# A pair's scales brought to their partitions in two transfers, one for each head, instead of one

### Which function is being tuned?

```python
s = sigmoid(x @ Ws)                          # 8 gates per token
vals, idx = top_k(s, 3)                      # the three largest stay, the others are 0
scores = zeros_like(s).at[bi, ti, idx].set(vals)
attn = softmax(einsum('bhid,bhjd->bhij', q * DH ** -0.5, k))
out  = einsum('bhij,bhjd->bhid', attn, v)    # H = 8 heads of 64
proj = einsum('bhtd,hde->bhte', out, Wo) + bo[None, :, None, :]
return einsum('bhte,bth->bte', proj, scores)
```

### What does the change do?

The transfer of a pair's scales is issued as two, one for each head: each reads one row of 512 scales 64 times onto 64 partitions. The semaphore that counts their arrival goes up by 32 for a pair instead of 16, and the two waits on it are changed with it.

```diff
                 if k >= 2:
-                    sp.wait_ge(scale_t_ready[p % 2], 16 * (k // 2))
+                    sp.wait_ge(scale_t_ready[p % 2], 32 * (k // 2))
...
                 if k >= 2:
                     sp.wait_ge(heads_scaled, k - 1)
-                src = scale_rows[p % 2]
-                sp.dma_start(scale_t[:, p % 2, :], bass.AP(src.tensor, src.offset, [[T, 2], [0, FD], [1, T]]))\
-                    .then_inc(scale_t_ready[p % 2], 16)
+                for a, own in enumerate((LOW, HIGH)):
+                    src = scale_rows[p % 2, a]
+                    sp.dma_start(scale_t[own, p % 2, :], bass.AP(src.tensor, src.offset, [[0, FD], [1, T]]))\
+                        .then_inc(scale_t_ready[p % 2], 16)
...
             def out_step(n, p):
                 dve.wait_ge(heads_ready, n * NP + (p + 1))
-                dve.wait_ge(scale_t_ready[p % 2], 16 * ((n * NP + p) // 2 + 1))
+                dve.wait_ge(scale_t_ready[p % 2], 32 * ((n * NP + p) // 2 + 1))
```

### What did one profiled run look like?

How to read it: one execution, slowest core, us unless ns; L and a number is a source line. 1 busy time by engine, 2 the same in 40 slices (tenths; PEclk the granted TensorE clock), 3 DMA queues, 4 the chain that set the end, 5 groups by cost and what they waited for, 6 DMA issues and landing times.

```text
span 1244.0 us, 18006 instructions
## 1 busy us (share of the span) xinstructions
PE 1089.9 (88%) x6156; PEld 757.3 (61%) x6156; DVE 851.6 (68%) x1734; ACT 814.5 (65%) x1941; POOL 428.6 (34%) x338
## 2 busy tenths in 40 slices
PE   3369898989989898998989899898989989898987
PEld 2346575656647565665757576575666667565655
DVE  7896978879696887965756565674756666564542
ACT  4157676667666766767766676676667676774753
POOL 7775839476583938601002010100201001010000
PEclk8589999999999999999999999999999999999998
DMA  4023333343334324333333333424332432433340
GB/s 118 0 60 88 96 91 85 87 100 85 86 88 99 89 73 102 90 86 85 88 91 80 94 79 93 100 71 102 95 91 77 105 89 74 108 93 93 85 105 26
DMA packets 72810, 107.12 MB, mean 86 GB/s; under 512 B 16118, under 2 KB 23310, under 8 KB 72718
## 3 DMA queue, kind: packets, MB, share of 16 engines
q1 hardware_dynamic: 72718, 105.96, 34.0%
HBM read 20.19 MB, written 2.36 MB: 18 GB/s over the span
## 4 chain that ended last, share of the span: by engine, by line
PE 39%; DMA 17%; DVE 15%; SPq 12%; ACT 7%; POOL 6%; issue 4%; DVEq 0%; POOLq 0%; ACTq 0%
DMA scale_t<-scale_rows 14%; PE heads_out L1699 8%; PE turned L1684 7%; PE side L1714 5%; PE scores L1676 4%; PE scores L1677 4%; DVE s_o L1340 3%; DVE neg_max L1236 3%; SPq L605 3%; POOL a_prod L554 2%; POOL a_prod L561 2%; SPq L632 2%; SPq L604 2%; ACT probs L962 2%; PE misc L1627 2%
## 5 line engine op out<-in xcount | busy, mean ns | idle before, releaser
L1236 DVE TENSOR_REDUCE neg_max<-scores 128x1 f32<-128x512 f32 x512 | 343.2, 677 | 189.3 <-PE scores L1677 188.1
L962 ACT ACTIVATE probs<-scores,neg_max 128x512 f32<-128x512 f32 x512 | 356.7, 697 | 133.3 <-DVE neg_max L1236 130.5
L968 ACT ACTIVATE probs_t<-turned 128x512 f32<-128x512 f32 x512 | 308.7, 603 | 200.2 <-PE turned L1684 198.4
L1684 PE MATMUL turned<-ident,probs 128*128 128x128 f32 x2048 | 321.1, 280 | 36.2 <-ACT probs L962 35.0
L1684 PEld LDWEIGHTS turned<-ident,probs 128*128 128x128 f32 x2048 | 254.2, 144 | 123.7 <-ACT probs L962 68.9
L1676 PE MATMUL scores<-k_lo,q_rows 128*128 128x512 f32 x512 | 255.3, 499 | 16.4 <-DMA k_twice<-k_hi 15.6
L1699 PE MATMUL heads_out<-probs_t,v_sb 128*64 128x512 f32 x1008 | 231.3, 601 | 1.5 <-DVE out_t L1259 1.4
L1677 PE MATMUL scores<-k_twice,q_rows 128*128 128x512 f32 x512 | 207.9, 406 | 0.0
L761 POOL TENSOR_TENSOR scale<-gate,recip 128x8 f32<-128x8 f32 x63 | 13.4, 213 | 471.1 <-DVE recip L1244 471.1
L1676 PEld LDWEIGHTS scores<-k_lo,q_rows 128*128 128x128 f32 x512 | 100.8, 197 | 75.3 <-issue 70.7
L1699 PEld LDWEIGHTS heads_out<-probs_t,v_sb 128*64 128x64 f32 x1008 | 67.0, 137 | 121.3 <-issue 117.8
(11 more groups left out here) (208 smaller groups left out, 1428.8 us busy)
## 6 DMA issues: line engine op xcount, KB each, us to landing
q_rows<-q_hi SPq DMA_DIRECT2D x126, 256.0 KB, 3.8
k_twice<-k_hi SPq DMA_DIRECT2D x252, 128.0 KB, 2.4
q_rows<-q_lo SPq DMA_DIRECT2D x126, 128.0 KB, 3.7
scale_t<-scale_rows SPq DMA_DIRECT2D x63, 256.0 KB
scale_rows<-scale_turned SPq DMA_DIRECT2D x126, 2.0 KB
out_dram<-x_all SPq DMA_DIRECT2D x7, 256.0 KB, 2.3
gate_t<-gate_turned SPq DMA_DIRECT2D x64, 12.0 KB
x_all<-in_L_attn_a_x_dram SPq DMA_DIRECT2D x2, 256.0 KB, 3.3
```

Source lines behind the costliest of these rows:

```text
L962: nc.scalar.activation(probs[:, u % 4, :], scores[u % 3][:, :], ACT.Exp, bias=neg_max[:, u:u + 1], accum_out=row_sum[:, u:u + 1]).then_inc ...
L968: nc.scalar.activation(probs_t[:, h % 4, :, t * P:(t + 1) * P], turned[u % 2][:, :].rearrange("p (c q) -> p c q", c=NT), ACT.Copy)\
L1236: nc.vector.tensor_reduce(neg_max[:, u:u + 1], scores[u % 3][:, :], AX.X, ALU.max, negate=True)\
L1684: last = nc.tensor.transpose(tile_of(turned[u % 2], c), probs[:, u % 4, c * P:(c + 1) * P], ident[:, :])
```

### How long did it take before?

| | us |
|---|---|
| median of 3 runs (1245.24 to 1247.52) | 1245.99 |
| the profiled execution | 1245.75 |
| its span | 1244.0 |
| TensorE (PE) busy | 1089.9 (88%) |
| VectorE (DVE) busy | 851.6 (68%) |
| ScalarE (ACT) busy | 814.5 (65%) |
| GpSimd (POOL) busy | 428.6 (34%) |

### Did it help?

The kernel now needs 4.7% less time.

| | before | after |
|---|---|---|
| median, us (4 runs each) | 1245.62 | 1186.74 |
| lowest to highest, us | 1244.36 to 1247.52 | 1186.32 to 1189.69 |
| span of the profiled execution, us | 1244.0 | 1184.9 |
| PE busy, us | 1089.9 (88%) | 1073.6 (91%) |
| mean granted TensorE clock | 0.960 | 0.968 |

The kernel is faster: ratio 0.9531, 95% interval 0.9511 to 0.9551. That is 58.9 us less; 35.6 were forecast. The granted clock is the share of TensorE's full clock, 2.4 GHz, that it was given; 0.50 is its lower level, 1.2 GHz.

What follows compares the result with a forecast made beforehand. It took TensorE, busy 88%, and the wait of VectorE's scaling step as what matters. Of 67.9 us idle, 0.56 to 0.75 gave 38 to 51 us, lowered to about 36: 1210 us, from 1190 to 1234.

Steps and rivals of the forecast that it cites:

- The engines that share a transfer: Scales' transfer: about two DMA engines carry it; with outer dimension 64 all share it, landing about 4 us sooner.
- The extra issue: Queue that also places q and k: 63 added issues of 0.56 us, 35 us in all, mostly during waits; some placements delayed.
- The first half of the program: After the wait there, a chain through GpSimd and VectorE keeps its own length; some unstated part of the gain taken off.
- The worth of VectorE's idle time: Waits before VectorE's scaling: 0.56 to 0.75 of 67.9 us counts, the share TensorE stood in two waits; 38 to 51 us.
- the two discounts: Taken off the 38 to 51 us, for the first half's chain and placements delayed by the extra issue, leaving about 36 us.
- Slower after all, at 1258 us: Scales' transfers: 64 one-row reads no quicker, a third of 35 us added issues on the ending chain; slower given 0.06.

Runs made afterwards that it cites:

- all pairs late: Kernel after the change, with every pair's two transfers divided along the 512 tokens, outer dimension still the two heads: 1282.18 us, ratio to the kernel before 1.0277.

### Why was the prediction right in its direction and wrong in its size?

**The main cause of the outcome.** The one transfer of a pair ran on two of the 16 DMA engines, because its outer dimension was the two heads; each of the two transfers now has an outer dimension of 64 and runs on all 16. At a wait in the middle of the program the scales are there 3.5 us after the first issue instead of 7.2 us, and over the span VectorE's idle time ahead of the scaling falls from 67.9 to 4.3 us. Shown by: the DMA packets under 512 bytes rose by 30 for each pair, as they do if each engine of a transfer closes with one and their number goes from 2 to 2 x 16; two transfers for each pair that keep an outer dimension of two took 1282.2 us, with 93.9 us of that idle time; and with only the two pairs of four that VectorE ever waited for on 16 engines, and the others on two, the kernel took 1187.6 us, as with all four. No run kept a single transfer with another dimension outermost, so whether the second issue is needed is not shown.

**The engines that share a transfer: right.** The forecast read two engines off a DMA share of 0.10 and 40 GB/s, and expected both halves 3 to 3.5 us after the first issue. The trace has 3.5 us at that wait, and 2.9 us from issue to landing for a half, where the forecast's measure, a placement of the same size, lands in 2.4.

**The extra issue: nearly harmless, where the forecast took something off for it.** With 63 more issues the k placements still land after 2.4 us, and those of q 0.1 to 0.2 us later. TensorE's wait for k went from 15.6 to 17.1 us, and SyncE's share of the chain that ended last fell from 12% to 8%.

**The first half of the program: right to give something, wrong to discount.** The forecast took some time off because a chain through GpSimd and VectorE follows the wait there and keeps its length. Five of its periods went from 72.1 to 70.9 us on average: 6.0 us saved, for 6.7 us of idle time that went, 0.90 of it.

**The worth of VectorE's idle time: here the step failed.** It was put at 0.56 to 0.75 of its length, the time that TensorE stood beside it in two waits, then lowered by the two discounts to 36 us of 67.9, that is 0.53; a change of TensorE's busy time was put at nothing. Measured: 58.9 us for 63.6 us of idle time that went, 0.93. TensorE's ledger shows where the rest lies. Its span fell by 59.1 us; 42.8 us of that is less idle time (154.1 to 111.3 us), 0.67 of VectorE's 63.6 us and inside the forecast's bounds before the discounts. The other 16.3 us is less *busy* time for the same 6156 matmul instructions, a term that the sum did not have. The windows view shows it by the period, four of the kernel before and then four of the kernel after (length, busy time of PE, PEld, which is TensorE's loading of weights, DVE, ACT and POOL, granted clock, DMA share, GB/s):

```profile
598.61:672.71 74.10, 67.28 (x404) 47.60 (x403) 45.56 (x109) 50.91 (x122) 8.65 (x18) 1.00 0.35 87
672.71:746.83 74.12, 68.66 (x404) 48.89 (x403) 45.47 (x109) 51.03 (x122) 8.65 (x18) 0.98 0.34 87
746.83:820.56 73.73, 68.64 (x404) 48.67 (x403) 45.45 (x108) 51.03 (x122) 8.65 (x18) 0.98 0.36 91
820.56:894.75 74.19, 67.25 (x404) 47.59 (x403) 45.48 (x109) 50.93 (x122) 8.63 (x18) 1.00 0.36 90
```

```profile
587.58:656.24 68.66, 66.63 (x404) 47.63 (x403) 45.80 (x109) 50.84 (x122) 8.64 (x18) 1.00 0.38 94
656.24:724.37 68.13, 66.58 (x404) 47.62 (x403) 45.70 (x108) 50.74 (x122) 8.67 (x18) 1.00 0.38 95
724.37:793.24 68.87, 66.59 (x404) 47.62 (x403) 45.71 (x109) 50.75 (x122) 8.67 (x18) 1.00 0.41 97
793.24:861.73 68.49, 66.57 (x404) 47.62 (x403) 45.70 (x108) 50.73 (x122) 8.66 (x18) 1.00 0.41 97
```

Before, TensorE is idle for 5.1 to 6.9 us of such a period (length less PE busy), after for 1.6 to 2.3 us. Its busy time falls from 67.3 to 66.6 us against a period at the full clock, and from 68.7 us against one at 0.98. There a stretch at half the clock, 1.2 GHz, follows the wait. In one of the gaps of the kernel before TensorE stood 2.67 us, and 3.4 us at 0.50 followed (timeline, then windows view):

```profile
707.25 0.79 PE L1627 MATMUL misc<-xt_lo,w_hi 128*128 128x512 f32 x1 [2.67 <-DVE q_lo L1188]
...
707.30:710.70 3.40, 3.40 (x11) 2.71 (x12) 2.66 (x5) 2.71 (x8) 0.00 (x0) 0.50 0.34 78
```

Over the span the trace has 18 such stretches before, 99.8 us in all, and 10 after, 75.1 us. At half the clock 24.7 us fewer are worth up to 12.4 us of TensorE's work, an estimate that takes it as busy throughout. Busy time fell at the full clock too, in the periods above from 67.3 to 66.6 us.

That a low stretch after such a wait can cost time by itself was shown where pair 2 alone came late, its transfers kept at an outer dimension of two and the others as changed. With 12 useless matmuls in each of 8 gaps that this left on TensorE, the kernel took 1224.3 us instead of 1242.6, at nearly the same idle time of VectorE (43.6 and 45.7 us), and the clock stayed full behind these gaps. The Trainium skill, "TensorE: Matmul & The Clock Gate", section "HAM oscillation — how this bites in real kernels", describes a wait for a DMA that leaves TensorE at half its clock for the work after it; this case's trace agrees with 0.50.

**What stays open** is how much of the 58.9 us the clock alone gave. Before the change, the periods with a low stretch are no longer than those without (74.12 and 73.73 against 74.10 and 74.19 us): they have more busy and less idle time, and VectorE's next wait, pair 2's, is shorter in them (2.2 and 1.6 against 3.4 and 3.2 us). So part of the 16.3 us would have been spent waiting at a full clock. With the gaps filled, pair 2 alone coming late cost 37.6 us for 39.3 us of added idle time, 0.96 (1.05 by the profiled execution): a price close to the wait's whole length comes about without a low clock behind the waits. Filling the gap at pair 1's wait in the kernel before only moved the low stretches to pair 2's wait (1248.6 us, the kernel before beside it 1244.8), and so didn't separate them.

**Slower after all, at 1258 us: not so.** The way there was that 64 reads of one row on all engines are no quicker, and that a third of the added issues falls on the chain that sets the end. They are quicker, 2.9 us for a half, and SyncE's share of that chain fell.

### What carries over to other kernels?

Look at the outermost dimension of a transfer's access pattern before its bytes: a low DMA share while one transfer is awaited (here 0.10 of 16 engines) can mean that it is confined, and a second issue of 0.6 us brought the scales 3.7 us sooner. Price a wait not by what the busiest engine stands beside it alone, but also by that engine's busy time in periods with and without the wait, clock column included. And waits in a row cover each other: with pair 2 alone late VectorE stood 40.9 us at it, with all pairs late 25.8 us.

### What did the runs show of the hardware that was not expected?

- A wait can cost more than its length: 55.9 us of time for 41.4 us of added idle time with pair 2 alone late, and some 17 us came back when useless matmuls kept TensorE busy in the gaps and its clock full behind them.
- Of two ways to divide the same 256 KB in two, one along the heads and one along the tokens, the second, whose outer dimension stays two, was 95 us slower than the first, and 36 us slower than not dividing at all.
